# Attention on one core: the three placements of k are issued one slot later, behind that slot's row of maxima

### What is the reference?

```python
Q = split_heads(query @ Wq.T)      # query = layernorm(x)
K = split_heads(key @ Wk.T)        # key = value = ctx_1024
V = split_heads(value @ Wv.T)
scores = jnp.einsum('bhqd,bhkd->bhqk', Q, K) / scale
attn = jax.nn.softmax(scores, axis=-1)
ctx = jnp.einsum('bhqk,bhkd->bhqd', attn, V)
x = x + tanh(g_xattn[l]) * (ctx @ Wo.T + bo)
```

### What does the change do?

In the loop over the slots, `place_k(nxt)` is issued in slot 3 and no longer in slot 2. In slot 3 it stands behind `max_row(cur, 2)`.

```diff
@@ def both(nxt, cur, prev, after), on SP
                         if nxt is not None and s == 2:
                             place_q(nxt)
+                        if nxt is not None and s == 3:
                             place_k(nxt)
```

### What does the profiler show before the change?

How to read it: one execution, slowest core, us unless ns; L and a number is a source line. 1 busy time by engine, 2 the same in 40 slices (tenths; PEclk the granted TensorE clock), 3 DMA queues, 4 the chain that set the end, 5 groups by cost and what they waited for, 6 DMA issues and landing times. The chain is left out here.

```text
span 1552.8 us, 38750 instructions
## 1 busy us (share of the span) xinstructions
PE 1302.0 (84%) x13108; PEld 1037.2 (67%) x13108; DVE 943.5 (61%) x2172; ACT 946.3 (61%) x1899; POOL 694.0 (45%) x544
## 2 busy tenths in 40 slices
PE   0378888877999945888988569999699999999997
PEld 0157766755666623767776446666588888888886
DVE  8367776776766763777777775555344444444443
ACT  2157776764777731767777356666466666666664
POOL 6257776650555542666767407710023232322222
PEclk9889998885999986999998569999899999999999
DMA  7344454302600003553342118976687777878782
GB/s 217 76 102 111 105 106 91 71 2 70 201 0 0 0 1 68 107 99 69 81 95 34 55 55 297 327 259 217 238 235 234 227 235 230 238 223 245 217 245 72
DMA packets 127934, 215.65 MB, mean 139 GB/s; under 512 B 19108, under 2 KB 108902, under 8 KB 115815
## 3 DMA queue, kind: packets, MB, share of 16 engines
q1 hardware_dynamic: 112288, 197.55, 44.3%
q0 software_dynamic: 14304, 16.93, 5.8%
q10 hardware_dynamic: 1256, 0.03, 0.1%
HBM read 149.14 MB, written 66.89 MB: 139 GB/s over the span
## 5 line engine op out<-in xcount | busy, mean ns | idle before, releaser
L444 POOL TENSOR_TENSOR att_p_lo<-att_p_f,att_p_hi 128x512 f16<-128x512 f32 x256 | 290.4, 1157 | 132.2 <-ACT att_p_hi L712 130.6
L1666 POOL DMA_INDIRECT out<-exp_y,exp_dest x78 | 120.9, 1550 | 329.9 <-issue 292.8
L1747 ACT ACTIVATE exp_h_f<-exp_hid,exp_b 128x256 f32<-128x256 f32 x312 | 147.8, 474 | 161.1 <-PE exp_hid L265 128.9
L1796 DVE TENSOR_TENSOR exp_h_lo<-exp_h_f,exp_h_hi 128x256 f16<-128x256 f32 x312 | 129.7, 426 | 165.9 <-ACT exp_h_hi L1749 165.9
L711 ACT ACTIVATE att_p_f<-att_score_t 128x512 f32<-128x512 f32 x256 | 156.1, 610 | 94.0 <-PE att_score_t L551 91.1
L797 DVE TENSOR_REDUCE att_neg_mx<-att_score 128x4 f32<-128x512 f32 x256 | 169.4, 677 | 39.7 <-PE att_score L535 36.8
L263 PE MATMUL exp_hid<-exp_xt_hi,exp_w 128*128 128x256 f16 x624 | 170.9, 274 | 1.7 <-DMA exp_w<-w_split 1.7
L263 PE MATMUL exp_out<-exp_w,exp_h_hi 128*128 128x256 f16 x624 | 170.5, 273 | 0.8 <-DVE exp_h_lo L1796 0.8
L264 PE MATMUL exp_hid<-exp_xt_lo,exp_w 128*128 128x256 f16 x624 | 171.0, 274 | 0.0
L265 PE MATMUL exp_hid<-exp_xt_hi,exp_w 128*128 128x256 f16 x624 | 171.0, 274 | 0.0
L265 PE MATMUL exp_out<-exp_w,exp_h_lo 128*128 128x256 f16 x624 | 170.1, 273 | 0.0
(11 more groups left out here) (267 smaller groups left out, 3829.4 us busy)
## 6 DMA issues: line engine op xcount, KB each, us to landing
exp_w<-w_split SPq DMA_DIRECT2D x78, 1024.0 KB, 5.2
qk<-att_qk SPq DMA_DIRECT2D x32, 512.0 KB, 2.9
disp_raw<-L_w SPq DMA_DIRECT2D x16, 1024.0 KB, 8.0
w_split<-disp_cut SPq DMA_DIRECT2D x16, 1024.0 KB, 4.9
early_q_st<-qk SPq DMA_DIRECT2D x96, 128.0 KB, 4.4
att_k_st<-qk SPq DMA_DIRECT2D x48, 256.0 KB, 6.7
sorted<-ffn_blank SPq DMA_DIRECT2D x1, 10140.0 KB, 33.8
exp_xg<-sorted SPq DMA_DIRECT2D x39, 260.0 KB, 3.7
```

The costliest lines, as they stand in the source:

```text
L444: nc.gpsimd.tensor_tensor(p_lo[:, bi % 2, j, :], p_f[:, j, :], p_hi[:, bi % 2, j, :], ALU.subtract).then_inc(plo_done, 1)
L1747: nc.scalar.activation(h_f[:, f % SLOTS, :], hid[f % SLOTS][:, 0:TILE], ACT.Gelu_apprx_tanh, bias=b1[par][:, f:f + 1])
L1796: nc.vector.tensor_tensor(h_lo[:, f % SLOTS, :], h_f[:, f % SLOTS, :], h_hi[:, f % SLOTS, :], ALU.subtract)\
```

### What were the times without the change?

| | before |
|---|---|
| time, median of 3 | 1560.8 us |
| profiled execution: its own time | 1554.68 us |
| profiled execution: span | 1552.8 us |
| PE (TensorE) busy | 1302.0 us, 84% |
| DVE (VectorE) busy | 943.5 us, 61% |
| ACT (ScalarE) busy | 946.3 us, 61% |
| POOL (GpSimd) busy | 694.0 us, 45% |
| row of maxima: DMA issue to landing, 29 issues from 109 to 323 us | 1.6 / 2.5 / 8.1 us (min/median/max) |
| placement of k: DMA issue to landing, 42 issues from 129 to 817 us | 3.5 / 6.7 / 8.9 us |

### What happened to the run time?

Change in run time: -0.65%.

| | before | changed |
|---|---|---|
| time, median of 4 | 1560.95 us | 1552.01 us |
| lowest to highest | 1559.5 to 1563.29 | 1547.02 to 1553.2 |
| profiled execution, own time / span | 1554.68 / 1552.8 | 1547.02 / 1545.1 |

The ratio is 0.9935 with a 95% interval of 0.991 to 0.996: the changed kernel is faster, by 8.9 us between the medians. In the changed kernel every line number past the added line is one higher (L551 is L552, L535 is L536).

The account below looks back on a forecast made before the run. Both attention layers were taken as bound by TensorE and, once per group of four batch elements, by a load. 14 x (1.25 - 0.3) = 13 us off, plus 1 us of clock, gave 1547 us, range 1536 to 1561.

Parts of the forecast that it names:

- main term: Slot 0, each of 14 groups: one bank of transposed scores and four transposes move ahead of the stall, 1.25 us.
- the 4.2 us charged for late landing: Queue, 14 groups: k is issued later, so 0.3 us of later landing was charged for each group.
- the stall would stay and pass from the row to k: Slot 0: the new group's first score matmul needs k, which lands about when the row landed before.
- the stalls before were 3 to 5 us each: Start of the next group's slot 0: TensorE stands still for element 2's row of maxima, 3 to 5 us, 14 groups.
- the row would land some 4 us earlier: Queue: ahead of k's 0.77 MB, the row lands with q's last piece, about when TensorE wants it.
- a shorter stall would give 1 us of clock back: Just behind the stall TensorE runs at half speed; a shorter stall may return a little, 1 us in all.
- The way to a slower time: Queue runs dry before k's descriptors come: k lands 2 us later, 1571 us; chance of slower by over 0.2% 0.11.

### Why was the prediction right, and its main term too large?

What decides the time is how much of TensorE's work stands ahead of the wait for the group's last transfer. Before, the row of maxima landed behind the three placements of k, and with it one bank of transposed scores and four transposes lay behind the stall. With the row ahead, they run while k is still on its way, and k comes no later. With the same order of transfers but the new group's scores, which need k, put first on TensorE, the time was 1557.34 us against 1557.47 before, and with one and a half times the work put ahead of the wait it was 1540.03. With only the four transposes ahead it was 1548.7 against 1556.63 before.

Point by point:

- The forecast was 1547 us, 14 less than before; 1552.0 was measured, 8.9 less, ratio 0.9935 (0.991 to 0.996), inside the range of 1536 to 1561. Direction and mechanism held. That it is off by 5 us only is in part luck: the 4.2 us charged for late landing did not come about, and without them the forecast would have been 18.5 us less where 8.9 were measured.
- That the stall would stay and pass from the row to k: so it did, with 15.1 and 19.2 us of waits for k in the two layers.
- That the stalls before were 3 to 5 us each: they were 2.5 to 5.7 us.
- That the row would land some 4 us earlier, about when TensorE wants it: not quite. In layer 0 TensorE went on with it 3.4 us earlier (8.8 us after the first issue of q where it was 12.2, mean of 7 groups), but it still waited 10.8 us for it in layer 0 and 4.5 us in layer 1, some of the latter at other places. Those waits end before k is there and cost little: the kernel in which TensorE waits for the row only behind k, with just the transposes ahead, had a ratio of 0.9933.
- The step that failed is the size of the moved work, taken as 1.25 us for each of 14 groups. That is its length at half clock, behind the stall. Moved ahead of it, it runs at full clock and is 0.67 us, 9.4 us in all, where 8.9 were measured; what comes first behind the stall now takes the slow stretch over. With matmuls whose results nobody reads put into the stalls, and so at 0.97 to 0.98 of full clock, the change made five of six groups of layer 0 shorter by 0.68 us on average.
- That a shorter stall would give 1 us of clock back: no. Taking each quarter of a microsecond of the two attentions, TensorE's busy time at half clock was 68.6 us before and 72.3 us after in the profiles. At half clock work takes twice as long, so this costs 3.7 x 0.5 = 1.9 us; idle time of TensorE fell from 66.5 to 56.0 us. Together -10.5 + 1.9 = -8.6 us, where the two attentions are 9.1 us shorter. The Trainium skill, "TensorE: Matmul & The Clock Gate", section "Terms", puts the penalty at the throttled time times one less the granted share, the same half that this sum uses, here over TensorE's busy time alone. The sum comes within 0.5 us of the measured 9.1.
- That late issue of k would cost 0.3 us per group: on average 0.03 us (12.13 against 12.16 us from the first issue of q to TensorE's going on, 14 groups each). In two groups of layer 1 it was 1.5 us longer, 13.6 and 14.0 us where 12.1 and 12.4 were taken before, as k's last transfer took 7 us to land. Three other kernels with the same order on SP took 12.6 to 13.0 and 12.5 to 12.9 us there. So a part of it comes back at these places; the other 0.6 to 1.5 us stay with this one execution, and no run explains them.
- The way to a slower time, a queue that runs dry between q and k, cost nothing that shows. In most groups the strip stays at 6 to 9 tenths from q's last issue until k has landed. In one it falls to 2 tenths, at 658.5 us, and TensorE still goes on 11.5 us after the first q; in the last group of layer 1, where k is issued latest, it falls to 1 or 2 tenths in three other kernels with this order, for about half a microsecond.

What stays open is how the clock's stretches fall. Single groups of the changed kernel came out 1.5 us longer or 1.9 us shorter than before, at 0.85 and 0.94 of full clock where it was 0.89 and 0.90. With matmuls put into the stalls, at 0.97 to 0.98, five of six groups of layer 0 gained 0.5 to 0.8 us each, so the clock made most of that unevenness; what moves the clock from group to group no run here shows.

### What carries over to other kernels?

When a stall ends with two transfers of one queue that land together, the trace names the last; ask what each consumer would find if it came alone. A small transfer put ahead of a large one on the same queue is worth here only the engine's work that stands between the two waits, counted at the clock that it will have in its new place: 0.67 and not 1.25 us for each group. Look at that work one by one, as some of it may need neither transfer: four transposes alone kept a ratio of 0.9933, where the whole change has 0.9935. Issuing the large one 1 to 2 us later cost 0.03 us a group, with the queue still at work when it came.

### What did the runs show of the hardware that I had not expected?

- A stall cut in two, with 0.6 to 0.8 us of matmuls between, did not save the clock: in the group at 197 to 211 us of the changed kernel TensorE stood 1.6 us and then 2.6 us, and the granted clock was at half speed for 10.2 us (from 200.5), where one stall of 4.3 us before went with 6.8 us (202.1 to 208.9). Filling the stalls with matmuls lifted the mean clock of the two attentions from 0.90 and 0.91 to 0.97 and 0.98.
- In both kernels with 20 to 40 more matmuls per group, one group per layer had a wait of TensorE of 4.9 to 7.3 us that no semaphore and no transfer ended, and took 6 to 11 us longer than its neighbours. What causes it no run shows. Such filling paid 8.4 us all the same, and 21.0 us together with the change.
